# Placing and announcing the blocks of TensorE's program: a jump at the start and twelve never-taken branches

## The diff under test

TensorE's instruction stream is cut into named parts. At the start the program jumps over its first part to a later place where the ten dummies now stand, jumps back to the first part (the transposes and the beginning of q), and from there on jumps past the dummies to the part called `second`. Twelve times after that, `cut(n)` puts in a branch on `never < 0` with `never` = 0, so it is never taken; it names the part two further on as its target, and a hint for it stands at the beginning of the part before it (`announce`). Two plain jumps to the instructions that follow (`part`) are added so that the last names exist. The products, their order after the dummies and all waits on semaphores are the same.

```diff
--- before.py
+++ after.py
@@ -56,6 +56,7 @@
 WARM_UP = 10
 KEEP_BUSY = (5, 4)
 ROWS = N + 1
+CUTS = 12
 
 
 def gnn_kernel(nc, x, weights, bias_t, bias_rows, b1_row, edge_cols, edge_w, edge_rows, type_w, out):
@@ -683,6 +684,30 @@
             def mm(o, l, r, start, stop, shared=False):
                 return pe.matmul(o, l, r, start=start, stop=stop, skip_group_check=shared)
 
+            never = pe.alloc_register("never")
+            pe.reg_mov(never, 0)
+            ahead = []
+
+            def announce():
+
+                ahead.append(pe.mark_branch_hint_location())
+
+            def at(name):
+
+                nc.switch_bb(f"pe_{name}", parent=nc.cur_bb.parent)
+
+            def cut(n):
+
+                pe.br_lt(never, 0, on_true=f"pe_part{n + 2}", on_false=f"pe_part{n}").branch_hint(ahead[n])
+                at(f"part{n}")
+                if n + 1 < CUTS:
+                    announce()
+
+            def part(n):
+
+                pe.br(f"pe_part{n}")
+                at(f"part{n}")
+
             def wait_split(c, tile):
 
                 pe.wait_ge(lo_done, TPC * split_index(c) + tile + 1)
@@ -695,7 +720,7 @@
                 zh, zl = parts_of[z]
                 return [(zh, hi), (zh, lo), (zl, hi)]
 
-            def weights_stay(name, ci, z):
+            def weights_stay(name, ci, z, between=None):
 
                 c = (name, ci)
                 wait_raw(pe, c)
@@ -713,10 +738,14 @@
 
                 if ci < CPL - 1:
                     for t in range(TPC):
+                        if t and between:
+                            between()
                         for ot in range(KT):
                             last = columns_of(ot, t)
                 else:
                     for ot in range(KT):
+                        if ot == KT // 2 and between:
+                            between()
                         for t in range(TPC):
                             last = columns_of(ot, t)
                         if ot == KT // 2 - 1:
@@ -763,9 +792,9 @@
                     last = mm(ps[r, bank, k * N:(k + 1) * N], rows[:, c0:c0 + DH], a_s[:], True, True)
                 return last
 
-            pe.wait_ge(consts, 5)
-            keep_busy(WARM_UP)
-
+            pe.br("pe_warm")
+            at("first")
+            announce()
             pe.wait_ge(ev("scale0"), 1)
             for b in range(2):
                 pe.wait_ge(ev("h0"), b + 1)
@@ -783,12 +812,26 @@
             for b in range(3):
                 last = mm(ps[:, 5 + b, :], coef[:], erow[:, b * HALF:(b + 1) * HALF], True, True)
             last.then_inc(ev("cells"), 1)
-            weights_stay("q", 1, h_t)
+
+            def warm_up():
+
+                pe.br("pe_second")
+                at("warm")
+                pe.wait_ge(consts, 5)
+                keep_busy(WARM_UP)
+                pe.br("pe_first")
+                at("second")
+
+            weights_stay("q", 1, h_t, warm_up)
             pe.wait_ge(ev("h_t"), 2)
-            for ci in range(2, CPL):
+            cut(0)
+            for ci in (2, 3):
                 weights_stay("q", ci, h_t)
-            for ci in range(CPL):
+            for ci in (0, 2):
+                cut(1 + ci // 2)
                 weights_stay("k", ci, h_t)
+                weights_stay("k", ci + 1, h_t)
+            cut(3)
 
             pe.wait_ge(ev("counted"), EC)
             pe.wait_ge(ev("edge_rows"), 4)
@@ -799,16 +842,17 @@
 
             pe.wait_ge(ev("q_t"), 2)
             weights_stay("iq", 0, q_t)
-            for ci in range(1, CPL):
-                weights_stay("iq", ci, q_t)
+            weights_stay("iq", 1, q_t, lambda: cut(4))
+            weights_stay("iq", 2, q_t)
+            weights_stay("iq", 3, q_t, lambda: cut(5))
 
             pe.wait_ge(ev("k_t"), 2)
-            for ci in range(2):
-                weights_stay("ik", ci, k_t)
+            weights_stay("ik", 0, k_t)
+            weights_stay("ik", 1, k_t, lambda: cut(6))
             pe.wait_ge(ev("present"), 1)
             pe.transpose(ps[0:N, 5, 2 * N:3 * N], cnt[:, 0, :], ident[0:N, 0:N]).then_inc(ev("cnt_tr"), 1)
-            for ci in range(2, CPL):
-                weights_stay("ik", ci, k_t)
+            weights_stay("ik", 2, k_t)
+            weights_stay("ik", 3, k_t, lambda: cut(7))
 
             pe.wait_ge(ev("iq_t"), 2)
             weights_stay("v", 0, h_t)
@@ -824,8 +868,11 @@
                         last = mm(ps[0:N, 4 + 2 * pair + odd, k * N:(k + 1) * N], q2t[r, kt, :], k2t[r, kt, :], True, True)
                         if k == 3:
                             last.then_inc(ev("scores"), 1)
-            for ci in range(1, CPL):
+            cut(8)
+            for ci in (1, 2):
                 weights_stay("v", ci, h_t)
+            cut(9)
+            weights_stay("v", 3, h_t)
 
             def transpose_probs(banks):
                 for b in banks:
@@ -847,15 +894,16 @@
 
             pe.wait_ge(ev("v_t"), 1)
             pe.wait_ge(ev("adjacency"), 2)
-            for ci in range(2):
-                weights_stay("iv", ci, k_t)
+            weights_stay("iv", 0, k_t)
+            cut(10)
+            weights_stay("iv", 1, k_t)
             transpose_probs(range(3))
             pe.wait_ge(ev("thirds"), 1)
             mm(ps[0:DH + 1, 7, 4 * N:5 * N], thirds[:], a2t[:], True, True)
             transpose_probs((3,))
             pe.wait_ge(ev("v_t"), 2)
-            for ci in range(2, CPL):
-                weights_stay("iv", ci, k_t)
+            weights_stay("iv", 2, k_t, lambda: cut(11))
+            weights_stay("iv", 3, k_t)
 
             def transpose_v2(blocks):
                 pe.wait_ge(ev("probs_t"), 4)
@@ -890,6 +938,7 @@
             pe.wait_ge(ev("a2_sum"), 1)
             transpose_v2(range(4))
             attention(range(4))
+            part(12)
             residual_layer("o", "attn", ev("attn_l"), ev("o_part"))
 
             def edge_weights(chunks):
@@ -900,6 +949,7 @@
                                   c == 0 and i == 0, c == EC - 1 and i == 2)
                 return last
 
+            part(13)
             pe.wait_ge(ev("b_lo"), 1)
             pe.wait_ge(ev("stats1"), 1)
             into_parts(pick_b[:, 0, :], b_parts, (0,)).then_inc(ev("l1b_mm"), 1)
```

## The computation

```python
h = relu(layernorm(x))                      # the same ahead of each layer
q, k, v = h @ wq.T + bq, h @ wk.T + bk, h @ wv.T + bv
q2, k2, v2 = q @ wiq.T + biq, k @ wik.T + bik, v @ wiv.T + biv
attn = softmax(q2 @ k2.T / 8 + mask)        # 16 heads of 64
x = x + (attn @ v2) @ wo.T + bo
x = x + h @ W_sparse.T + bias               # 1,536 weights at the edges
x = x + A2 @ (h @ W.T + b)                  # degrees normalise the edges
x = x + A3 @ (relu(A3 @ (h @ W1) + b1) @ W2) + b2
```

## Where the time went without the edit

| what | before |
|---|---|
| time, median of 3 runs | 129.26 us (129.22 to 129.58) |
| the profiled execution's own time | 129.09 us |
| its span in the trace | 127.3 us |
| TensorE, products | 119.7 us busy, 94% of the span, 2,025 instructions |
| TensorE, weight loads | 110.2 us busy, 87%, 2,025 instructions |
| VectorE / ScalarE / GpSimd | 71.6 / 47.1 / 24.6 us busy |
| all instructions | 4,495 |
| TensorE's mean granted clock | 0.996 of full speed |
| share of the weight queue in the DMA engines' span | 71.1% |
| chain that ended last, by engine | TensorE 88%, VectorE 4%, DMA 3%, "issue" 2%, ScalarE 1% |

### Profiler output for the unedited kernel

One profiled execution on the slowest core, in us unless ns is written; L12 is line 12 of the kernel. 1 busy time (PEld: TensorE's weight loads), 2 busy tenths in 40 slices (PEclk: granted clock), 3 DMA queues, 4 the chain that ended last, 5 costly groups with the idle time before them and its releaser, 6 DMA issues.

```text
span 127.3 us, 4495 instructions
## 1 busy us (share of the span) xinstructions
PE 119.7 (94%) x2025; PEld 110.2 (87%) x2025; DVE 71.6 (56%) x146; ACT 47.1 (37%) x90; POOL 24.6 (19%) x55
## 2 busy tenths in 40 slices
PE   3999999999997999979999999999999999999990
PEld 3977999999997998968899999988798888788970
DVE  2678999803200303524923019789837799967741
ACT  4176800000000003400890639389942598007110
POOL 5028799800580000000072000000000000000000
PEclk9999999999999999999999999999999999999998
DMA  4999999999999999999779996899990000000004
GB/s 128 382 406 417 410 422 394 407 415 390 430 407 422 409 430 409 425 409 379 296 224 404 389 402 270 306 407 420 420 394 21 0 0 0 5 0 0 0 5 124
DMA packets 5853, 36.83 MB, mean 289 GB/s; under 512 B 1181, under 2 KB 1278, under 8 KB 1482
## 3 DMA queue, kind: packets, MB, share of 16 engines
q1 hardware_dynamic: 5138, 36.38, 71.1%
q10 hardware_dynamic: 696, 0.17, 0.7%
HBM read 36.15 MB, written 0.39 MB: 287 GB/s over the span
## 4 chain that ended last, share of the span: by engine, by line
PE 88%; DVE 4%; DMA 3%; issue 2%; ACT 1%; DVEq 0%
PE ps L684 85%; DMA xa<-x 3%; DVE stats L488 2%; PE ps L834 1%; DVE u L654 1%; PE ps L865 1%; DVE mv L492 1%; DVE xa L678 0%; PE ps L818 0%; DVE u L520 0%; DVE a_s L658 0%; DVE a_s L519 0%; ACT set_a_hi L359 0%; ACT w96t L426 0%; DVE rstd L496 0%
## 5 line engine op out<-in xcount | busy, mean ns | idle before, releaser
L684 PE MATMUL ps<-h_t,raw 128*64 128x96 f32 x768 | 33.0, 247 | 1.0 <-issue 1.0
L684 PEld LDWEIGHTS ps<-h_t,raw 128*64 128x64 f32 x768 | 32.0, 137 | 2.0 <-issue 1.8
L464 DVE TENSOR_TENSOR w_lo<-raw,w_hi 128x2048 fp32r<-128x2048 f32 (+1 forms) x11 | 22.4, 2090 | 0.0
L684 PE MATMUL ps<-k_t,raw 128*64 128x96 f32 x512 | 22.3, 247 | 0.0
L684 PEld LDWEIGHTS ps<-k_t,raw 128*64 128x64 f32 x512 | 21.6, 137 | 0.4 <-issue 0.2
L352 ACT ACTIVATE w_hi<-raw 128x2048 fp32r<-128x2048 f32 x10 | 18.7, 1907 | 6.5 <-DMA raw<-weights 6.5
L390 ACT ACTIVATE dsq<-deg 96x2 f32<-96x2 f32 x1 | 0.2, 204 | 34.2 <-DVE deg L580 34.2
L684 PE MATMUL ps<-q_t,raw 128*64 128x96 f32 x256 | 11.1, 247 | 0.7 <-issue 0.7
L684 PEld LDWEIGHTS ps<-q_t,raw 128*64 128x64 f32 x256 | 10.8, 137 | 0.9 <-issue 0.8
L684 PE MATMUL ps<-ident 128*128 128x128 f32 x38 | 7.1, 359 | 2.1 <-POOL digit L270 2.1
L400 ACT ACTIVATE arena<-arena,nmx 96x96 f32<-96x96 f32 x16 | 5.7, 361 | 8.5 <-DVE nmx L604 8.5
(11 more groups left out here) (148 smaller groups left out, 159.1 us busy)
## 6 DMA issues: line engine op xcount, KB each, us to landing
raw<-weights SPq DMA_DIRECT2D x34, 1024.0 KB, 7.4
xa<-x SPq DMA_DIRECT2D x1, 384.0 KB, 3.5
out<-xa SPq DMA_DIRECT2D x1, 288.0 KB, 2.6
out<-xa ACTq DMA_DIRECT2D x1, 96.0 KB, 2.1
xa<-bias_rows SPq DMA_DIRECT2D x2, 16.0 KB
bt<-bias_t ACTq DMA_DIRECT2D x1, 24.0 KB, 12.2
ecol_i<-edge_cols ACTq DMA_DIRECT2D x1, 18.0 KB, 3.5
arena<-edge_rows ACTq DMA_DIRECT2D x1, 12.0 KB
```

What stands on the lines that cost most here:

```text
L464: dve.tensor_tensor(w_lo[:, i % SPLIT_RING, s], raw[:, raw_slot(c), s], w_hi[:, i % SPLIT_RING, s].bitcast(f32), ALU.subtract)\
L684: return pe.matmul(o, l, r, start=start, stop=stop, skip_group_check=shared)
```

## Forecast, written ahead of the run

TensorE was taken to bound the kernel where the change acts. Pauses removed, 1.68 us, less 0.2 for branches and 0.2 for the start, gave about 1.3 us: from 129.26 to 128.0 us, range 127.2 to 129.4 us.

## Timing with the edit

New time over old: 1.060, so slower.

| what | before | after |
|---|---|---|
| time, median | 129.42 us (129.22 to 129.68, 4 runs) | 138.24 us (136.90 to 140.18, 4 runs) |
| ratio of the times | 1 | 1.060, 95% interval 1.054 to 1.065 |
| the profiled execution's own time / its span | 129.09 / 127.3 us | 139.01 / 137.3 us |
| TensorE's mean granted clock | 0.996 | 0.963 |

A forecast was written before the change was run, and what follows sets the result against it.

The forecast's parts named there:

- That the pauses come from TensorE's program arriving late: In the weight-holding stages, TensorE's pauses at 38.40, 55.71 and 62.61 us were read as its program arriving late behind weights.
- That the announcements would take the pauses away: In the weight-holding stages, all three pauses go: 0.70 + 0.81 + 0.17 = 1.68 us, all on the path.
- That they only move fetches earlier: Each block, announced earlier, should be asked for about two blocks ahead; the change moves the fetch and computes the same.
- That the start costs 0.2 us: At the start, dummies' 2.12 us wait for constants covers the jump; only 0.23 us delay is free; cost put at 0.2.
- That the branches cost 0.2 us: Twelve never-taken compare-and-branches in TensorE's program cost perhaps 0.2 us together, by estimate, if the sequencer runs ahead.
- The strongest way to the other side: Branches empty read-ahead (1.2 us), jump costs 0.5 us, announced block displaces a needed one, pauses stay: 131.0 us; slower: 0.15.

## Looking back

### Why the prediction was wrong

It said 128.0 us (127.2 to 129.4) and the kernel took 138.24 us, against 129.42 us before.

**What cost the time.** TensorE's program reaches it in blocks of 256 instructions, one DMA packet of 16 KB each (blocks are counted from 0 here), and two things in the change disturbed the order or the time of these packets: the announcements and the jump. An announcement is the hint that names, for a branch that is never taken, the part it would go to.

First, an announced block is fetched in place of the next one, not besides it. When TensorE enters a block, one fetch follows, if there is something to fetch; with an announcement standing, it is for the block two on. From then on every block comes early, but the one block between is missing: TensorE comes to its entry, and only then is it fetched. The trace doesn't name the block in a packet; that it is the announced one follows from where the pauses stand and from where they don't. With the announcements and no jump this pause was 4.44 us and the kernel took 133.9 us in its two fastest executions, against 129.2 us. With the first announcement left out the pause moved one block of 256 instructions on and measured 5.04 us (133.59 us), and with the jump as well 4.93 us (136.13 us). With the jump and the branches but no announcements (133.02 us) there was no pause over 0.92 us.

Second, the jump enters block 1 at 0.95 us, and so block 2 is fetched at 2.6 to 4.0 us, while x is being loaded. x landed 4.8 to 6.8 us after its issue in the four kernels with this early fetch, and 3.5 to 3.9 us in the four without. 15 of the 16 updates that tell of x's landing came by 4.0 to 4.6 us either way; only the last was late, 1.0 to 1.1 us after the early packet's end in three of the four kernels. The jump alone made 134.15 us, against 129.20 us; with the same jump inside the first block there was no early fetch, and the real work began at 7.03 us, as it does before at 6.99 us.

**That the pauses come from TensorE's program arriving late** was right: those of before, 0.70, 0.81 and 0.17 us, were read as waits for it. Each stands at a boundary of 256 instructions and ends 1.3 to 1.6 us after an instruction packet does. In the kernel before, a packet moved 2.4 to 3.7 us after a block was entered as long as the weights filled the engines. The Trainium skill ("Runtime: NRT & Kernel Launch", Instruction fetch mechanics) says that the sequencer fetches the next 16 KiB block over a DMA queue of its own while it executes the current one; the trace agrees, with packets of 16,384 bytes in a queue apart. The same page's section The ~15µs preamble/postamble breakdown has instruction fetch go through a port of its own; what the trace shows are DMA packets, and the early one met the load of x.

**That the announcements would take the pauses away**, 1.68 us, was right for the steady state and low: once block 3 was entered, at 34.12 us, there was none, and that stretch up to the last layers took 2.52 us less. 1.67 us of that are the idle time; the products themselves took 0.85 us less, which the prediction had not counted.

**That they only move fetches earlier** is the step that failed. It left no price for the block that is skipped: 4.4 to 5.0 us of pause, and behind it a stretch at the lower clock.

**That the start costs 0.2 us**, because the dummies wait for their constants anyway, was the second. The jump's target was at hand (the dummies began at 2.12 us before and at 2.13 us after), but the block fetched behind it made x late. Real work began 1.80 us later. And the idle time had another price: the dummies ended at 6.10 us, TensorE idled 2.69 us, and its granted clock then showed 0.50, which is 1.2 instead of 2.4 GHz, so that the next 198 products took 12.42 instead of 9.27 us. In the change without its first announcement (profiled at 135.82 us) the idle time was 2.04 us, and the same stretch took 10.68 us. With jump and branches but no announcements it was 1.66 us, and the clock did not fall. After the long pause the clock fell once more, and that cost 1.87 us; with the announcements and no jump, 2.51 us. The Trainium skill ("TensorE: Matmul & The Clock Gate", Part 1) says that the clock follows how busy the engine has been of late; the trace agrees.

**That the branches cost 0.2 us** can't be told from nothing: with jump and branches the kernel took 133.02 us (131.96 to 135.03), with the jump alone 134.15 us (133.36 to 134.88).

**The strongest way to the other side** named the right thing, an announced block that pushes out one still needed, but priced it as pauses that stay, with 1.2 us for branches and 0.5 us for the jump, and gave 131.0 us. The late start alone was 1.80 us.

**What stays open.** The two losses don't simply add: the announcements alone cost 4.7 us and the jump alone 5.0 us, but together, by the ratio, 7.7 us. x landed 1.5 us later with the jump alone than in the full change, so that the two starts differ; why the early packet moved at 2.59 us in one and at 4.02 us in the other, no run shows. With jump and announcements together there are 18 packets, not 16, and a second pause of 1.70 us, in the one profile there is of that kernel; without the first announcement, or without the jump, they are gone. It looks as if two blocks were fetched twice, the one fetched at the start being overwritten by the announced one and this one by the next, but the early packet, at 4.02 us, came after the first announcement was executed at 2.98 us, so it may have held the announced block. TensorE can hold at least three blocks (with the jump alone, block 2 was fetched at 2.59 us while most of block 0 was still to run, and blocks 0 and 1 were not fetched again); how many more, and which gives way, these runs don't show. And no run announced the block that comes next, so whether that would take the pauses away without a hole is not known.

### What to carry to other kernels

Where an engine pauses for nothing at equal distances in its program, count instructions: a multiple of 256 points to its own code arriving late. An announcement redirected the next fetch here: announcing two blocks ahead bought three short pauses, 1.68 us in all, with one long one of 4.4 to 5.0 us. To announce the next block first would be the way round by this reading; no run tried it. And in the first microseconds a block of code competes with the load that everything waits for: keep early jumps inside the first block. A load is there only when its last part is, so one packet in front of one part of 16 is enough to hold up all of it.

### What was not expected of the hardware

An announcement wasn't acted on when it was executed. With no jump the first was executed at 2.73 us, and the packet taken for its block moved at 13.58 us, 3.0 us after block 1 was entered, like the fetches of the kernel before (2.4 to 3.7 us). A taken jump into a block already at hand took 0.32 us, and the first product behind it was not late. And one packet of 16 KB beside the 384 KB of x, which itself took 1.0 to 2.3 us, went with a landing of x that was 1.3 to 3.3 us later than in the kernel before, where it took 3.5 us.
